# Cross attention: keys transposed on TensorE and plain fp32 scores on row halves

**Profiler page.** One profiled execution on the slowest core, in us unless ns is written; L12 is line 12 of the kernel. 1 busy time (PEld: TensorE's weight loads), 2 busy tenths in 40 slices (PEclk: granted clock), 3 DMA queues, 4 the chain that ended last, 5 costly groups with the idle time before them and its releaser, 6 DMA issues. The chain is left out here.

```text
span 1329.7 us, 33149 instructions
## 1 busy us (share of the span) xinstructions
PE 1211.8 (91%) x10880; PEld 1018.6 (77%) x10880; DVE 996.6 (75%) x2439; ACT 608.4 (46%) x1985; POOL 603.7 (45%) x838
## 2 busy tenths in 40 slices
PE   7988988999888999889987999999999999889998
PEld 6777777778777778778766777777777777679998
DVE  5588888888888888888855777777777777866764
ACT  3444444444444444444453555555555555542221
POOL 0355565555565555655543444444443444322221
PEclk9999999999999999999999999999999999989999
DMA  8221211111111111111132000000000000000000
GB/s 324 97 64 50 65 48 47 59 51 47 50 61 47 47 61 50 47 56 55 47 127 96 1 0 0 0 0 0 0 0 0 0 0 0 33 1 18 16 8 24
DMA packets 26475, 56.50 MB, mean 42 GB/s; under 512 B 3137, under 2 KB 7617, under 8 KB 24769
## 3 DMA queue, kind: packets, MB, share of 16 engines
q1 hardware_dynamic: 26432, 55.96, 12.6%
HBM read 53.86 MB, written 2.10 MB: 42 GB/s over the span
## 5 line engine op out<-in xcount | busy, mean ns | idle before, releaser
L460 POOL TENSOR_TENSOR arena<-arena 128x384 f32<-128x384 f32 x128 | 131.2, 1025 | 279.9 <-DVE arena L1152 279.9
L573 ACT ACTIVATE arena<-ps,arena 128x257 f32<-128x257 f32 x256 | 119.2, 471 | 208.2 <-DVE arena L1135 208.2
L786 PE MATMUL ps<-arena 128*128 (+1 forms) x1536 | 212.0, 287 | 0.0
L786 PEld LDWEIGHTS ps<-arena 128*128 128x128 f32 x1536 | 185.5, 194 | 19.0 <-issue 2.6
L910 PE MATMUL ps<-arena 128*128 (+1 forms) x1280 | 170.2, 281 | 0.1
L910 PEld LDWEIGHTS ps<-arena 128*128 128x128 f32 x1280 | 157.3, 192 | 8.7 <-issue 0.8
L976 PE MATMUL ps<-arena 128*128 128x256 f32 x512 | 127.2, 391 | 0.0
L976 PEld LDWEIGHTS ps<-arena 128*128 128x128 f32 x512 | 94.2, 191 | 36.0 <-issue 25.3
L654 ACT COPY arena<-ps 128x256 f32<-128x256 f32 x128 | 41.4, 375 | 155.9 <-PE ps L950 155.9
L723 PE MATMUL ps<-rarena 128*128 128x256 f32 x384 | 111.0, 289 | 0.5 <-DVE rarena L1318 0.5
L724 PE MATMUL ps<-rarena 128*128 128x256 f32 x384 | 108.8, 283 | 0.0
(11 more groups left out here) (113 smaller groups left out, 2885.0 us busy)
## 6 DMA issues: line engine op xcount, KB each, us to landing
arena<-in_kvT SPq DMA_DIRECT2D x64, 257.0 KB, 2.7
arena<-in_kvn SPq DMA_DIRECT2D x64, 256.0 KB, 2.9
arena<-in_pairs SPq DMA_DIRECT2D x8, 1024.0 KB, 7.7
arena<-in_x SPq DMA_DIRECT2D x2, 1024.0 KB, 9.6
arena<-in_qS SPq DMA_DIRECT2D x1, 2048.0 KB, 10.0
arena<-in_gu SPq DMA_DIRECT2D x2, 1024.0 KB, 11.1
arena<-in_oS SPq DMA_DIRECT2D x1, 2048.0 KB, 8.0
out<-arena SPq DMA_DIRECT2D x8, 256.0 KB, 2.1
```

Of the source, the lines that this page charges most:

```text
L460: nc.gpsimd.tensor_tensor(m1[:, i], m1[:, i], m2[:, i], ALU.add).then_inc(rope_added, 1)
L573: nc.scalar.activation(at[:, i, e], SC(t, p)[:, e, 0:L], ACT.Exp, bias=nmax[:, i, e:e + 1], accum_out=rsum[:, i, e:e + 1]).then_inc(exp_do ...
L786: last = nc.tensor.matmul(QB(i)[:, cols], A[:, kc, p, cols], hnT[:, kc, tok], start=kc == 0, stop=kc == KD - 1)
```

**Timings so far.**

| what | value |
|---|---|
| time, median of 3 runs | 1334.14 us (1333.66 to 1334.67) |
| the profiled execution's time | 1331.51 us |
| its span | 1329.7 us |
| PE busy | 1211.8 us (91%) |
| PEld busy | 1018.6 us (77%) |
| DVE busy | 996.6 us (75%) |
| ACT busy | 608.4 us (46%) |
| POOL busy | 603.7 us (45%) |
| HBM read | 53.86 MB |

**Reference program.**

```python
x = x + xattn(layernorm(x), ctx)       # x: 64 x 32 x 256 fp32, ctx: 64 x 257 x 64
x = x + attn(layernorm(x))             # causal self attention, 32 heads, 8 of keys
x = x + ffn(layernorm(x))              # silu gate, 1024 hidden

def xattn(hidden_q, kv_c):             # 16 heads
    q_hk = (hidden_q @ Wq.T).reshape(Bv, Sv, H, K)
    q_big = rope(einsum('bshk,hkq->bshq', q_hk, w_kc_q))                  # 192 wide
    kv_r = rope(kv_c)                                                     # 257 x 64 for each batch
    q_r = einsum('bshq,hqr->bhsr', q_big, W_qr)
    k_r = einsum('bld,hdr->bhlr', kv_r, W_kr)
    attn = softmax(einsum('bhsr,bhlr->bhsl', q_r, k_r))
    ctx_c = einsum('bhsl,bld->bhsd', attn, kv_r)
    ctx = einsum('bhsd,hkd->bshk', ctx_c, w_kc_kv).reshape(Bv, Sv, H * K)
    return ctx @ Wo.T
```

**Change tried.** The transposed context is no longer loaded, and neither it nor the queries are split. GpSimd ropes only the rows, one batch earlier than before. TensorE multiplies each chunk of roped rows with the identity, once for each half of the output's partitions, into bank 6 of PSUM beside the queries (`KX`); ScalarE copies that to `KT` (fp32). The scores are one fp32 product for each row half, with fp32 queries that ScalarE copies out. New waits keep the uses of bank 6 apart. The scores have 257 columns, without the padded 258th.

```diff
-        kraw = carve(2, 2, L)
-        assert top[0] <= raw0 + PAIR
...
-        KZ = rcarve(BT, 2, LE)
-        qh = rcarve(2, 2, BT, P)
-        ql = rcarve(2, 2, BT, P)
+        KT = xcarve(BT, L)
+        xq = xcarve(2, 2, BT, P)
...
-            return ps[:, 0:2, 0:LE] if is_tile(t, NT - 1) and p % 2 else ps[:, 2:4, 0:LE]
+            return ps[:, 0:2, 0:L] if is_tile(t, NT - 1) and p % 2 else ps[:, 2:4, 0:L]
         TR = ps[:, 4:6, 0:(LC + 1) * P]
         QT = ps[:, 6, :]
+        KX = ps[:, 6, P:P + L]
...
-                at_least(sp, kz_roped, roped)
-                sp.dma_start(kraw[:, i], a["kvT"][bass.ds(b, 1)].rearrange("o p a l -> (o p) a l")).then_inc(ld_kv[i], 16)
                 sp.dma_start(nraw[:, i], a["kvn"][bass.ds(b, 1)].rearrange("o p c d -> (o p) c d")).then_inc(ld_kv[i], 16)
...
-            def rope_transposed(i, loaded):
+            def rope_rows(slot, i, batch, loaded):
 
                 pool.wait_ge(ld_kv[i], loaded)
-                nc.gpsimd.tensor_tensor(kraw[:, i], kraw[:, i], KCOS, ALU.mult).then_inc(kv_mul, 1)
-
-            def rope_rows(slot, i, batch):
-
                 nc.gpsimd.tensor_tensor(nraw[:, i], nraw[:, i], NCOS, ALU.mult).then_inc(rows_mul, 1)
                 pool.wait_ge(rows_mul, batch + 1)
...
-                if has_a and p % 2 and (p < 4 or has_q):
-                    rope_transposed((p // 2) % 2, 64 * t + (64 if p < 4 else 96))
-                if (p == 0 and has_a and has_prev) or (p in (2, 4) and has_a) or (p == 6 and has_a and has_q):
-                    slot = (p // 2 + 1) % 4
-                    if has_prev or p == 6:
-
-                        pool.wait_ge(av_done, n - 4)
-                    rope_rows(slot, slot % 2, 4 * t + p // 2 + 1)
+                if has_a and p % 2 == 0 and (p < 4 or has_q):
+
+                    if has_prev or p >= 4:
+
+                        pool.wait_ge(av_done, n - 2)
+                    rope_rows((p // 2 + 2) % 4, (p // 2) % 2, 4 * t + p // 2 + 2, 32 * t + (32 if p < 4 else 48))
...
-            pool.wait_ge(ld_tab, 64)
+            pool.wait_ge(ld_tab, 48)
             for b in range(2):
-                rope_transposed(b, 32)
-                if b == 0:
-                    step(-1, XP - 1, True, False, False, 1)
-                rope_rows(b, b, b)
+                rope_rows(b, b, b, 16)
+            step(-1, XP - 1, True, False, False, 1)
...
-            def keys_hi(batch, slot):
-
-                act.wait_ge(k_summed, batch + 1)
-                nc.scalar.copy(KZ[:, slot, 0, 0:L], kraw[:, slot % 2, 0]).then_inc(k_hi, 1)
+            def keys_out(batch, slot):
+
+                act.wait_ge(k_rows, batch + 1)
+                nc.scalar.copy(KT[:, slot], KX).then_inc(kz_roped, 1)
...
-                        nc.scalar.copy(q_part(qh, p, par), QT[:, 0:P].rearrange("p (b s) -> p b s", b=BT)).then_inc(q_hi, 1)
+                        nc.scalar.copy(q_part(xq, p, par), QT[:, 0:P].rearrange("p (b s) -> p b s", b=BT)).then_inc(q_ready, 1)
...
+                if has_a and p % 2 == 0 and (p < 6 or has_q):
+                    keys_out(4 * t + p // 2 + 1, (p // 2 + 1) % 4)
...
-                if has_a and p % 2 == 0 and (p < 6 or has_q) and (p or has_prev):
-                    keys_hi(4 * t + p // 2 + 1, (p // 2 + 1) % 4)
...
+            def transposed_keys(batch, slot):
+
+                pe.wait_ge(kv_roped, batch + 1)
+                for c in range(LC):
+                    for e in range(2):
+                        nc.tensor.matmul(KX[64 * e:64 * e + 64, c * P:(c + 1) * P], kvn[:, slot, c], ident,
+                                         start=True, stop=True)
+                for e in range(2):
+                    last = nc.tensor.matmul(KX[64 * e:64 * e + 64, L - 1:L], kvn[:, slot, LC + e], ident[:, e:e + 1],
+                                            start=True, stop=True)
+                last.then_inc(k_rows, 1)
...
-                    for term, (q, part) in enumerate(((qh, 0), (qh, 1), (ql, 0))):
-                        for e in range(2):
-                            rows = slice(64 * e, 64 * e + 64)
-                            last = nc.tensor.matmul(SC(t, p)[:, e], q[rows, par, p % 2, p // 2], KZ[rows, p // 2, part],
-                                                    start=term == 0, stop=term == 2)
+                    for e in range(2):
+                        rows = slice(64 * e, 64 * e + 64)
+                        last = nc.tensor.matmul(SC(t, p)[:, e], xq[rows, par, p % 2, p // 2], KT[rows, p // 2],
+                                                start=True, stop=True)
...
+                        if p % 2 and has_a:
+                            pe.wait_ge(kz_roped, 4 * t + p // 2 + 2 if p < 7 or has_q else 4 * NT)
...
+                if has_a and p % 2 == 0 and (p < 6 or has_q):
+                    if p == 0:
+                        pe.wait_ge(q_ready, n + 8)
+                    if p == 2 and has_prev:
+                        pe.wait_ge(op_evac, t)
+                    transposed_keys(4 * t + p // 2 + 1, (p // 2 + 1) % 4)
...
-            def keys_sum(batch, slot):
-
-                dve.wait_ge(kv_mul, batch + 1)
-                nc.vector.tensor_tensor(kraw[:, slot % 2, 0], kraw[:, slot % 2, 0], kraw[:, slot % 2, 1],
-                                        ALU.add).then_inc(k_summed, 1)
-
-            def keys_lo(batch, slot):
-                dve.wait_ge(k_hi, batch + 1)
-                nc.vector.tensor_tensor(KZ[:, slot, 1, 0:L], kraw[:, slot % 2, 0], KZ[:, slot, 0, 0:L],
-                                        ALU.subtract).then_inc(kz_roped, 1)
...
-                if next_keys:
-                    keys_sum(batch, slot)
...
-                if (p and has_q) or (not p and has_a):
-                    dve.wait_ge(q_hi, n + 8)
-                    nc.vector.tensor_tensor(q_part(ql, p, par), QT[:, 0:P].rearrange("p (b s) -> p b s", b=BT),
-                                            q_part(qh, p, par), ALU.subtract).then_inc(q_ready, 1)
...
-                if next_keys:
-                    keys_lo(batch, slot)
```

More of the change, by code:

```diff
@@ L30 @@
 L = 257
-LE = L + 1
 LC = L // P
@@ L66, in perceiver @@
     with ctx:
-        ARENA, RARENA = 37840, 15360
+        ARENA, RARENA, XARENA = 37840, 15360, 8192
         arena = ctx.enter_context(nc.sbuf_tensor("arena", [P, ARENA], F32))
+        with nc.sbuf_tensor("xarena", [P, XARENA], F32) as xarena:
+            pass
         rarena = ctx.enter_context(nc.sbuf_tensor("rarena", [P, RARENA], F32R))
@@ L79, in shaped @@
             return v
-        top, rtop = [0], [0]
+        top, rtop, xtop = [0], [0], [0]
         def words(shape):
@@ L94, in carve, with xcarve @@
             return shaped(arena[:, start:top[0]], shape)
+        def xcarve(*shape):
+            start = xtop[0]
+            xtop[0] += words(shape)
+            assert xtop[0] <= XARENA, xtop[0]
+            return shaped(xarena[:, start:xtop[0]], shape)
         def rcarve(*shape):
@@ L127, in perceiver @@
         XSIN = carve(CH, 32)
-        KCOS = carve(2, L)
         NCOS = carve(LC + 2, 2 * 64)
@@ L239, in perceiver @@
         lnF_lo = sem("lnF_lo")
-        k_summed = sem("k_summed")
-        k_hi = sem("k_hi")
-        q_hi = sem("q_hi")
         wf_hi = sem("wf_hi")
@@ L249, in perceiver @@
         kz_roped = sem("kz_roped")
-        kv_mul = sem("kv_mul")
+        k_rows = sem("k_rows")
         kv_roped = sem("kv_roped")
@@ L383, in _ @@
             sp.dma_start(XSIN, a["xsin"]).then_inc(ld_tab, 16)
-            sp.dma_start(KCOS, a["kcos"]).then_inc(ld_tab, 16)
             sp.dma_start(NCOS, a["ncos"]).then_inc(ld_tab, 16)
@@ L572, in step @@
                     for e in range(2):
-                        nc.scalar.activation(at[:, i, e], SC(t, p)[:, e, 0:L], ACT.Exp, bias=nmax[:, i, e:e + 1],
+                        nc.scalar.activation(at[:, i, e], SC(t, p)[:, e], ACT.Exp, bias=nmax[:, i, e:e + 1],
                                              accum_out=rsum[:, i, e:e + 1]).then_inc(exp_done, 1)
@@ L630, in _ @@
                 k += 1
-            for b in range(2):
-                keys_hi(b, b)
+            keys_out(0, 0)
             x_tiles(act, step)
@@ L888, in _ @@
             pe.wait_ge(lnT_evac, NT)
+            transposed_keys(0, 0)
             x_tiles(pe, step)
@@ L1089, in _ @@
             first_statistics(0)
-            nc.vector.memset(KZ[:, :, :, L:LE].rearrange("p b h o -> p b (h o)").bitcast(F32), 0.0)
-            dve.wait_ge(ld_tab, 64)
-            def keys_sum(batch, slot):
-                dve.wait_ge(kv_mul, batch + 1)
-                nc.vector.tensor_tensor(kraw[:, slot % 2, 0], kraw[:, slot % 2, 0], kraw[:, slot % 2, 1],
-                                        ALU.add).then_inc(k_summed, 1)
-            def keys_lo(batch, slot):
-                dve.wait_ge(k_hi, batch + 1)
-                nc.vector.tensor_tensor(KZ[:, slot, 1, 0:L], kraw[:, slot % 2, 0], KZ[:, slot, 0, 0:L],
```

(11 more changed lines are left out.)

**Outcome.** The edit hardly moved the run time (+0.41%).

The changed kernel takes 1340.15 us (median, 1338.26 to 1341.73) against 1334.8 us of the kernel before on the same chips (1331.11 to 1338.92): a ratio of 1.0041, 95% interval 1.003 to 1.0051. It is slower by 0.4%, where 1.1% faster was forecast.

The account below looks back on a forecast made before the run. TensorE was taken to bound the cross attention, held up by VectorE in a few steps of each tile. Waits -58, first keys -3, scores +9 and key transposes +38 sum to -14 us: 1320 us, between 1290 and 1349.

Parts of the forecast that it names:

- TensorE's waits for VectorE: Cross attention: waits for the normalised context and low part of the queries, 58 us over 128 steps, nearly all to go.
- the start: Wait for the first keys, two roundings by VectorE long: some 3 us shorter.
- the scores: Cross attention on TensorE: plain fp32 on row halves takes 0.70 us a step, 0.07 more, 9 us over 128 steps.
- the transposes of the keys: New TensorE work every second step of cross attention: about 0.6 us, 64 times, 38 us.
- the strongest way to the other side: fp32 row halves do not overlap (+36 us), a third of the waits stays: some 1367 us; slower in all 0.28.
- a third of the waits: TensorE's waits in cross attention: this share stays because other chains end just behind, so only 38 us go.
- those two ways: Cross attention: row halves not overlapping and a third of waits staying; near 1348 us if only one holds.
- VectorE's relief: Cross attention: sum of keys and low parts of keys and queries leave VectorE, 1.1 us a step, leaving it near 60% busy.

**Why the prediction was wrong.**

The forecast was 1320 us, from 1334 by a sum of -14 us: TensorE's waits for VectorE -58, the start -3, the scores +9, the transposes of the keys +38. The kernel took 1340.15 us, 0.4% more than before.

- **The main cause: TensorE's loop body became too long to be run again without fetching it.** The transposes of the keys make a round of two tiles longer, from 1480 to 1608 matmul and weight-load instructions, though the scores lose passes. At each of the six jumps back TensorE then has 3.2 to 3.8 us without work, with one transfer of 16 KB of instructions in it, and behind that 3.4 or 6.8 us at a granted clock of 0.50. With the same work but TensorE's tiles written out, so that nothing jumps, the changed kernel took 1306.26 us and not 1340.15: the jumps cost 33.9 us. The kernel before written out gained nothing (ratio 0.9987, 0.9971 to 1.0004). The kernel before with twice the tiles in its body, and no other change, took 6.6 us more (ratio 1.0047, 1.0031 to 1.0062), with two pauses at its two jumps.
- **The step that failed** is the sum itself: it added durations of work and waits, and took the jumps of the loop as free, because they were free in the trace of before. The 34 us were no term of it. Nor were they in the strongest way to the other side, which had the fp32 products on the two row halves not overlap and a third of the waits stay: near 1348 us with either, 1367 us with both. Neither came in the changed kernel: the row halves do overlap, in part, and the waits did not stay.
- **That the time lies inside the range given, 1290 to 1349 us, is luck.** The range allowed for those two ways and not for the jumps. By the forecast's own terms a third of the waits alone gives 1340 us (1334 - 38 - 3 + 9 + 38), and not 1348; that this meets the measured time is chance, since no such wait is left.
- **VectorE's relief was right, and somewhat small.** The forecast let 58 us of TensorE's waits for the context and for the low part of the queries go. In the stretch from 250 to 650 us, where they took 22.9 and 13.1 us, neither is left. A tile of the kernel before took 40.37 us and an undisturbed one of the changed kernel 38.99 us. With the added work of 8 x 0.07 + 4 x 0.55 us, the relief is 4.1 us a tile, where 58/16 = 3.6 us were counted. TensorE's time without work fell by 3.7 us a tile, as counted; where the other 0.4 us were is not shown.
- **The plain fp32 scores** were forecast at 0.07 us a step more, and cost 0.07 (0.56 to 0.63 us until the next group starts). Four passes in a row, at the 0.23 us that a full-array pass of 256 columns takes, would be 0.91 us: the two row halves overlap in part.
- **The transposes of the keys** were forecast at 0.6 us a batch and cost 0.55 us, 35 us of TensorE's time over 64 batches. They are the costly half of the change. With the fp32 scores alone, keys still loaded transposed, multiplied by GpSimd and summed by VectorE, the kernel took 1282.23 us, 4.0% less than before: VectorE's roundings went, and TensorE got only the 0.07 us a step. Against that the transposes cost 24 us net (1306.26 us with both halves and no jumps), not 35: VectorE has less to do with them, and without them TensorE still waits 0.4 to 0.5 us in most tiles.
- **The start** was forecast 3 us shorter. The wait of 2.5 us for the first keys became two of 0.6 and 0.7 us, and the first tile began 1.2 us earlier (65.4 against 66.6 us). That tile took 33.01 us in place of 36.65; one wait of 2.2 us and a stretch at a granted clock of 0.50 that it had before are gone.

Without the jumps the difference was -29 us (1306.26 against 1335.62): a faster kernel, and more so than forecast. Which length of body is the limit was not measured: a round of 1480 matmul and weight-load instructions (some 1590 with waits and register instructions) is not fetched again, one of 1608 (some 1726) is. Whether the length alone decides, or also where the body lies among the 16 KB blocks, was not tested.

**What to carry to other kernels.**

When a change adds instructions to the body of a hardware loop, count them for the engine that bounds, and look at the instruction queue of the trace: transfers that go on through all rounds, with idle time that nothing released at each jump back, mean that the body has become too long. Write the loop out for that engine alone or keep the body short; here the other engines kept their loops, since they meet it by semaphore counts. And before work is moved to the engine that bounds, do the half of the change that only removes work: here it was worth 53 us, and the other half cost 24 us by its work and 34 us by the jumps.

**What the runs showed of the hardware.**

- A pause at a jump costs more than itself: after 3.2 to 3.8 us without work TensorE ran 3.4 or 6.8 us at the 1.2 GHz level, so that a jump took 4.8 to 6.4 us in all.
- The pause goes with one instruction transfer: in all eight pauses of the two kernels that had them, the first matmul followed 2.7 to 3.1 us after the transfer's start. The pause was shorter (2.6 and 2.7 us against 3.2 to 3.8) where the transfer began just before it.
- Straight-line code of fourteen tiles streamed in with no pause at all, 3 to 4 transfers of 16 KB in each tile of 39 us. The loop that was fetched again had 9 a round, more than the 6.7 that its some 1726 instructions fill at 257 in a transfer.
- The Trainium skill ("Runtime: NRT & Kernel Launch", section "Instruction fetch mechanics") gives TensorE room for 2048 instructions. A round of 1608 matmul and weight-load instructions with about 120 others is below that, and was yet fetched again in every round: here the measurement decides.
- Two fp32 products on the two row halves of the array, each with both passes in a row, took 0.63 us until the next group, against 0.91 us for four full-array passes in a row (four times the 0.23 us measured for one).
